# Token mixing on VectorE, one bilinear form for the causal scores, and new engine orders in an attention and FFN kernel

### Which function is being tuned?

```python
x = x + attn_a(layernorm(x)); x = x + ffn(layernorm(x)); x = x + attn_b(layernorm(x)); x = x + ffn(layernorm(x))

def attn_a(x):                      # q = k = qk_w x + qk_b, 16 heads of 8
    scores = qk @ qk.T / sqrt(8) + where(hash_bit(q) == hash_bit(k), 0, -1e4)
    return softmax(scores) @ v      # the key's hash needs the longest |k| of its head over all 512 tokens

def ffn(x):
    x_prev = concat([0, x[:-1]])
    xr, xk = mu_r * x + (1 - mu_r) * x_prev, mu_k * x + (1 - mu_k) * x_prev
    return sigmoid(xr @ W_r.T) * (relu(xk @ W_k.T) ** 2 @ W_v.T)

def attn_b(x):
    Q, K, V = x @ Wq.T + bq, x @ Wk.T + bk, x @ Wv.T + bv
    return softmax(where(causal, Q @ K.T / sqrt(128), -inf)) @ V
```

### What was edited?

- `REST`: the mixing of `F1` and `F2` goes to VectorE (`f_step`, `f_mix`) in all units but the last, a single tile.
- The causal scores become a bilinear form. `c_form` multiplies Wq and Wk once; `c_q` makes the normalized tile times that form, and its product with the normalized tiles themselves is the score. The key product `c_k`, its evacuation and `kb` are gone. The key's bias term rides in one more column of `c_v`; `c_bias` and a small addition fold it into the exp's bias, as the diff has it.
- The causal mask is no product of TensorE any more: VectorE adds it while it takes the row extreme (`tensor_tensor_reduce`), writing the masked scores to SBUF, where ScalarE's exp reads them.
- The longest key of a head is found by VectorE over the token products and one transpose (`pre_long`), not by a product over all tokens. The parts of the hash that need only the dots go ahead (`pre_dot`).
- Copies, relu, squares and residual additions (`FLEX`) can stand on any of up to three engines, by the lists; squares go to ScalarE behind the last pair.
- The order of all four lists is new; five scores buffers become six, warm-up products go from 9 and 2 to 7, 1 and 1, and one more group of heads is selected by TensorE and not fetched by DMA. The loads are regrouped.

```diff
-WARM_UP, WARM_MORE = 9, 2
-E_BUFS = 5
+WARM_UP, WARM_MORE = 7, 1
+E_BUFS = 6
...
+FLEX = {"xt": "scalar", "relu": "scalar", "sq": "vector", "add": "vector", "cx": "scalar", "cq": "scalar", "cv": "scalar", "pt": "scalar"}
...
-REST = [(0, 0, 2, ("F1",)), (0, 2, 2, ()), (1, 0, 2, ("F1", "F2")), (1, 2, 1, ("F2",)), (1, 3, 1, ("F1", "F2"))]
+REST = [(0, 0, 2, ()), (0, 2, 2, ()), (1, 0, 2, ()), (1, 2, 1, ()), (1, 3, 1, ("F1", "F2"))]
...
+pre_norm:2 pre_v:0 pre_dot:0 pre_sel:1 pre_n2:0 pre_xn:2 pre_long:0 pre_sel:2 pre_turn:2 pre_len:0 pre_sel:3 pre_bits:0
...
+f_step:F2.1 c_rec:3.2 f_mix:F2.1 c_pv:3.2 c_rec:4.3 f_norm:F2.3 f_step:F2.2 f_aggr:F2.3 f_mix:F2.2 f_xn:F2.3 c_pv:4.3
+f_norm:F2.4 f_v:F2.0 f_aggr:F2.4 f_step:F2.3 f_mix:F2.3 f_xn:F2.4 f_v:F2.1 add:F2.1 f_v:F2.2 add:F2.2 f_v:F2.3 add:F2.3
+f_v:F2.4 add:F2.4
...
-SELECTS = [(0, 0, 0, 2), (0, 0, 2, 2), (0, 1, 0, 4)]
-HI_AT, LO_AT = (0, 1, 4), (2, 3)
-FETCHED = [(0, 2), (0, 3)] + [(1, q) for q in range(NQ)]
+SELECTS = [(0, 0, 0, 2), (0, 0, 2, 2), (0, 1, 0, 4), (0, 2, 0, 4)]
+FETCHED = [(0, 3)] + [(1, q) for q in range(NQ)]
...
                 elif name == "pre_n2":
                     b = step[1]
-                    by_head = free_bank(pe, plan, step, 1)
-                    keep_busy(step, by_head)
+                    to = free_bank(pe, plan, step)
+                    keep_busy(step, to)
                     pe.wait_ge(HA.sq_ready, pieces_through(b))
-                    nc.tensor.matmul(by_head[0:HEADS, 0:L], n2_of[:], qk_sq[:, b, :], start=True, stop=True).then_inc(HA.rows_summed, 1)
-                    to = free_bank(pe, plan, step)
                     for t in range(T):
                         last = nc.tensor.matmul(to[:, t * HEADS:(t + 1) * HEADS], qk_sq[:, b, t * P:(t + 1) * P], n2_of[:],
                                                 start=True, stop=True)
                     last.then_inc(HA.n2_summed, 1)
+                elif name == "pre_long":
+                    b = step[1]
+                    to = free_bank(pe, plan, step)
+                    pe.wait_ge(HA.token_max_ready, b + 1)
+                    nc.tensor.transpose(to[0:HEADS, 0:P], n2_longest[:, b, :], ident[:]).then_inc(HA.rows_summed, 1)
...
-                elif name in ("c_q", "c_k"):
+                elif name == "c_form":
+                    to = free_bank(pe, plan, step)
+                    pe.wait_ge(rest_loaded, 16)
+                    pe.wait_ge(bound_loaded, 16)
+                    nc.tensor.matmul(to[:, 0:VB], rest_in[:, WQB:WQB + P], rest_in[:, WKB:WKB + VB], start=True, stop=True)
+                    nc.tensor.matmul(to[:, VB:VB + 1], rest_in[:, WKB:WKB + P], bound_in[:, BQ:BQ + 1], start=True, stop=True)
+                    nc.tensor.matmul(to[:, VB + 1:VB + 2], bound_in[:, BQ:BQ + 1].broadcast_to((P, P)), bound_in[:, BK:BK + 1],
+                                     start=True, stop=True).then_inc(form_summed, 1)
+                elif name == "c_q":
                     u = plan.rest[step[1]]
                     to = free_bank(pe, plan, step)
-                    pe.wait_ge(CA.xT_ready, u.i + 1)
-                    weights, done = (WQB, CA.q_summed) if name == "c_q" else (WKB, CA.k_summed)
-                    nc.tensor.matmul(to[:, 0:u.width], rest_in[:, weights, :], xT_b[:, u.b, u.cols], start=True, stop=True).then_inc(done, 1)
+                    pe.wait_ge(form_ready, 1)
+                    pe.wait_ge(*ready(plan, CA.xt_by, ("cx", u.i)))
+                    nc.tensor.matmul(to[:, 0:u.width], rest_in[:, FORM:FORM + P], xT_b[:, u.b, u.cols], start=True,
+                                     stop=True).then_inc(CA.q_summed, 1)
                 elif name == "c_v":
                     u = plan.rest[step[1]]
                     to = free_bank(pe, plan, step)
-                    pe.wait_ge(CA.xT_ready, u.i + 1)
+                    pe.wait_ge(form_ready, 1)
+                    pe.wait_ge(*ready(plan, CA.xt_by, ("cx", u.i)))
                     for n, t in enumerate(u.ts):
-                        last = nc.tensor.matmul(to[:, n * P:(n + 1) * P], xT_b[:, u.b, t * P:(t + 1) * P], rest_in[:, WVB, :],
+                        last = nc.tensor.matmul(to[:, n * VB:(n + 1) * VB], xT_b[:, u.b, t * P:(t + 1) * P], rest_in[:, BKB:BKB + VB],
                                                 start=True, stop=True)
                     last.then_inc(CA.v_summed, 1)
                 elif name == "c_score":
                     u, t = plan.rest[step[1]], step[2]
                     to = free_bank(pe, plan, step)
-                    pe.wait_ge(CA.q_ready, u.i + 1)
-                    pe.wait_ge(CA.k_ready, u.i + 1)
-                    if u.i == 0 and t == 0:
-                        pe.wait_ge(causal_ready, 1)
-                        pe.wait_ge(ident_bf_ready, 1)
-                    nc.tensor.matmul(to[:, 0:(t + 1) * P], qb[:, u.b, t * P:(t + 1) * P], kb[:, u.b, 0:(t + 1) * P], start=True, stop=False)
-                    nc.tensor.matmul(to[:, t * P:(t + 1) * P], ident_bf[:], causal_bf[:], start=False, stop=True).then_inc(CA.scores, 1)
+                    pe.wait_ge(*ready(plan, CA.q_by, ("cq", u.i)))
+                    nc.tensor.matmul(to[:, 0:(t + 1) * P], qb[:, u.b, t * P:(t + 1) * P], xT_b[:, u.b, 0:(t + 1) * P], start=True,
+                                     stop=True).then_inc(CA.scores, 1)
...
+        def evacuate(eng, me, plan, step):
+            name = step[0]
+            if name in ("xt", "relu"):
+                N, u = FFN[step[1]], plan.rest[step[2]]
+                turned = name == "xt"
+                frm = bank_of(plan, (("f_turn" if turned else "f_k"),) + step[1:])[:, 0:u.width]
+                to = xt(N, u) if turned else act_k[:, u.b, u.cols]
+                eng.wait_ge(N.turned if turned else N.k_summed, u.i + 1)
+                done = (N.xt_by if turned else N.relu_by)[me]
+                if me == "vector":
+                    work = nc.vector.tensor_copy(to, frm) if turned else nc.vector.tensor_scalar_max(to, frm, 0.0)
+                else:
+                    work = nc.scalar.copy(to, frm) if turned else nc.scalar.activation(to, frm, ACT.Relu)
+                work.then_inc(done, 1)
...
+            elif name == "sq":
+                N, u = FFN[step[1]], plan.rest[step[2]]
+                eng.wait_ge(*ready(plan, N.relu_by, ("relu",) + step[1:]))
+                kept = act_k[:, u.b, u.cols]
+                if me == "scalar":
+                    work = nc.scalar.activation(kept, kept, ACT.Square)
+                else:
+                    work = (nc.vector if me == "vector" else nc.gpsimd).tensor_tensor(kept, kept, kept, ALU.mult)
+                work.then_inc(N.act_by[me], 1)
...
-                    nc.scalar.activation(prob[:, t, 0:(t + 1) * P], bank_of(plan, step)[:, 0:(t + 1) * P], ACT.Exp,
-                                         bias=neg_max[:, u.b, t:t + 1], accum_out=sums[:, u.b, t:t + 1]).then_inc(CA.exp_done, 1)
+                    nc.scalar.activation(prob[:, t, 0:(t + 1) * P], prob[:, t, 0:(t + 1) * P], ACT.Exp, scale=-1.0,
+                                         bias=exp_bias[:, u.b, t:t + 1], accum_out=sums[:, u.b, t:t + 1]).then_inc(CA.exp_done, 1)
...
+        def hash_dots(ch, b, dot):
+            ad, e = key[:, b, 0], key[:, b, 4]
+            ch.inc(nc.vector.scalar_tensor_tensor(ad, dot, -1.0, dot, ALU.mult, ALU.max))
+            ch.inc(nc.vector.tensor_scalar(hq[:, b, 0], dot, 0.0, None, ALU.is_ge))
+            ch.inc(nc.vector.tensor_scalar(hq[:, b, 1], dot, 0.0, None, ALU.is_lt))
+            ch.sync()
+            ch.inc(nc.vector.tensor_tensor(e, ad, dot, ALU.mult))
+            ch.mark("dots", b)
...
+                elif name == "c_bias":
                     u = plan.rest[step[1]]
-                    dve.wait_ge(CA.k_summed, u.i + 1)
-                    nc.vector.tensor_scalar(kb[:, u.b, u.cols], bank_of(plan, step)[:, 0:u.width], bound_in[:, BK:BK + 1], None,
-                                            ALU.add).then_inc(CA.k_ready, 1)
+                    dve.wait_ge(*ready(plan, CA.v_by, ("cv", u.i)))
+                    nc.vector.tensor_scalar(key_bias[:, u.b, u.tslice], vb[:, u.b, u.tslice, 0], form_bias[:, 1:2], None,
+                                            ALU.add).then_inc(CA.bias_ready, 1)
                 elif name == "c_score":
                     u, t = plan.rest[step[1]], step[2]
                     dve.wait_ge(CA.scores, u.done(t))
-                    nc.vector.tensor_reduce(neg_max[:, u.b, t:t + 1], bank_of(plan, step)[:, 0:(t + 1) * P], AX_X, ALU.max,
-                                            negate=True).then_inc(CA.max_ready, 1)
-                elif name == "c_pturn":
+                    if u.i == 0 and t == 0:
+                        dve.wait_ge(causal_ready, 1)
+                    if u.b > 0:
+                        dve.wait_ge(CA.p_turned, t + 1)
```

(148 more changed lines are left out.)

348 lines of the change are left out of this document (160 added, 188 removed).

### What did one profiled run look like?

The page is one execution under the profiler, slowest core; times in us unless marked ns, Lnnn a source line. Parts: engine busy times, 40 slices in busy tenths (PEclk is TensorE's granted clock), DMA queues, the critical chain, the costliest instruction groups (busy, mean ns, idle before and its releaser), DMA issues.

```text
span 120.5 us, 3207 instructions; the slowest of 8 cores (118.8 to 120.5 us)
## 1 busy us (share of the span) xinstructions
PE 110.7 (92%) x1145; PEld 64.8 (54%) x1145; DVE 79.3 (66%) x306; ACT 88.6 (74%) x154; POOL 24.7 (20%) x39
## 2 busy tenths in 40 slices
PE   6759978899999999999999999999989999999980
PEld 2133463234535454573543445477568798689960
DVE  2465998602403387596649849649688999899880
ACT  4125889798997999998999799997426775574520
POOL 3244350500000002027000400400631107204300
PEclk9995999999999999999999999999999999999999
DMA  2982612302502221000000000000000000000131
GB/s 55 185 189 101 179 44 69 99 10 70 153 19 94 96 91 56 5 0 0 5 0 0 5 3 0 0 5 0 5 0 0 3 0 0 5 3 0 46 107 34
DMA packets 4770, 5.24 MB, mean 43 GB/s; under 512 B 400, under 2 KB 4240, under 8 KB 4752
## 3 DMA queue, kind: packets, MB, share of 16 engines
q1 hardware_dynamic: 4752, 5.01, 15.1%
HBM read 3.17 MB, written 1.84 MB: 42 GB/s over the span
## 4 chain that ended last, share of the span: by engine, by line
PE 67%; DVE 10%; ACT 8%; issue 6%; DMA 3%; POOL 2%; SPq 1%; DVEq 0%; ACTq 0%
PE banks L737 18%; PE banks L718 10%; ACT e_buf L914 6%; PE banks L834 4%; PE banks L801 3%; DMA x_all<-x 3%; PE banks L819 3%; PE banks L789 3%; DVE xn L567 3%; PE banks L659 2%; PE banks L635 2%; PE banks L750 2%; PE banks L826 2%; PE banks L681 2%; PE banks L678 2%
## 5 line engine op out<-in xcount | busy, mean ns | idle before, releaser
L914 ACT ACTIVATE e_buf<-banks 128x1024 f32<-128x1024 f32 x64 | 61.4, 1030 | 5.1 <-PE banks L718 4.8
L737 PE MATMUL banks<-e_buf,v_aug 128*32 128x256 f32 x512 | 33.4, 384 | 0.7 <-POOL v_aug L575 0.6
L560 POOL TENSOR_TENSOR rstd<-mean_var,minus_half 128x2 f32<-128x2 f32 (+2 forms) x18 | 12.3, 688 | 74.7 <-DVE mean_var L973 74.7
L737 PEld LDWEIGHTS banks<-e_buf,v_aug 128*32 128x32 f32 x512 | 13.8, 109 | 13.2 <-issue 6.0
L718 PE MATMUL banks<-q,k 32*128 32x256 f16 x256 | 19.4, 273 | 1.2 <-DVE q L1046 0.8
L718 PEld LDWEIGHTS banks<-q,k 32*128 32x128 f16 x256 | 6.2, 92 | 17.1 <-ACT e_buf L914 11.8
L1100 DVE COPY u_sb<-banks 128x512 f32<-128x512 f32 x8 | 5.5, 687 | 12.1 <-PE banks L737 12.1
L567 DVE TENSOR_SCALAR xn<-x_all,mean_var,rstd 128x128 f32<-128x128 f32 x32 | 11.2, 410 | 3.1 <-POOL rstd L560 2.8
L966 DVE BATCH_NORM_STATS2 stats<-x_all 128x6 f32<-128x128 f32 x32 | 7.7, 281 | 3.0 <-DMA x_all<-x 2.8
L635 PE MATMUL banks<-ident,xn 128*128 128x128 f32 x32 | 6.7, 287 | 1.1 <-DVE xn L567 1.0
L1113 DVE SCALAR_TENSOR_TENSOR w_sel<-banks,hq 128x16 f32<-128x16 f32 x16 | 2.0, 167 | 7.6 <-PE banks L750 7.6
(11 more groups left out here) (135 smaller groups left out, 185.8 us busy)
## 6 DMA issues: line engine op xcount, KB each, us to landing
halves_dram<-hi SPq DMA_DIRECT2D x6, 128.0 KB, 2.3
k<-halves_dram SPq DMA_DIRECT2D x6, 128.0 KB
q<-halves_dram SPq DMA_DIRECT2D x6, 128.0 KB
halves_dram<-lo SPq DMA_DIRECT2D x4, 128.0 KB, 2.5
rest_in<-w_rest SPq DMA_DIRECT2D x1, 448.0 KB, 7.3
out<-x_all SPq DMA_DIRECT2D x3, 128.0 KB, 1.9
attn_in<-w_attn SPq DMA_DIRECT2D x1, 277.0 KB, 5.7
x_all<-x SPq DMA_DIRECT2D x2, 128.0 KB, 3.4
```

The costliest lines, as they stand in the source:

```text
L560: nc.gpsimd.tensor_tensor(rstd[:, N.i, b, tiles], mean_var[:, N.i, b, tiles, 1], minus_half[:, 0:len(ts)], ALU.pow).then_inc(N.pow_ready, 1)
L737: last = nc.tensor.matmul(to[32 * h:32 * h + 32, at * u.width:(at + 1) * u.width], v_aug[:, u.b, kt, q * HQ + h, :], e_buf[:, n % E_BUFS, ...
L914: nc.scalar.activation(e_buf[:, n % E_BUFS, 2 * pair:2 * pair + 2, :], s_buf[pair], ACT.Exp, scale=SCALE_A / SPLIT ** 2).then_inc(HA.exp_d ...
```

### How long did it take before?

| | before |
|---|---|
| measured time | 123.15 us (median) |
| profiled execution | 122.28 us, span of its slowest core 120.5 us |
| TensorE busy | 110.7 us (92%) |
| ScalarE busy | 88.6 us (74%) |
| VectorE busy | 79.3 us (66%) |
| GpSimd busy | 24.7 us (20%) |
| chain that ended last | TensorE 67%, VectorE 10%, ScalarE 8%, issue 6%, DMA 3% |

### What was predicted before the run?

TensorE was taken to bound the kernel where the change acts. Gains of 1.2 us near the start, 2.0 between the pairs and 1.5 behind them sum to 4.7 us, leaving 118.4 us, between 115.6 and 121.6 us.

### Did it help?

Faster: a run takes 1.2% less time than it did.

The changed kernel takes 121.68 us (median of 4), the kernel before 123.25 us beside it: a ratio of 0.988, 95% interval 0.985 to 0.990. It is faster by 1.2%, where 118.4 us was forecast, and lies just above the forecast range. A time here is the median of all executions; in some of them part of the cores is disturbed and the kernel runs some per cent longer, so kernels are compared by the ratio, which leaves those executions out.

The account below looks back on a forecast made before the run.

Parts of the forecast that it names:

- 1.2 us gained near the start: Near the start, a chain of small VectorE operations behind the norms: dropping the row product and taking dots early saves 1.2 us.
- the row product: TensorE's product for the norms, 1.02 us for each sequence; removing it was to take 2.0 us off TensorE.
- 2.0 us gained between the pairs: Between the pairs, ScalarE's exps are nearly as tight as TensorE, so 2.0 of 3.5 us were counted.
- the prediction's discount: Between the pairs: only 2.0 of 3.5 us counted, as ScalarE's exps are nearly as tight as TensorE.
- 1.5 us gained behind the pairs: Behind the pairs, VectorE's work stays about even and nearly bounds, so 1.5 of TensorE's 2.3 us come through.
- The rival, a masked reduction that makes VectorE the bound behind the pairs: Masked reduction takes twice the old time, about 3 us extra; kernel ends at 122.5 us, no change (within 2%: 0.18).

### Why was the prediction wrong?

**The cause of the outcome.** The kernel gained 1.2% and not 4%, since GpSimd's addition of the value bias was moved behind its norm of the second sequence. There it meets VectorE's four normalizations, which then take 3.1 us; one of them lasts 2.53 us and not 0.33. Those four stand in VectorE's list ahead of the rest of the hash, and TensorE waits 2.0 us for them and then runs at half the clock. With that one step put back, and nothing else, the changed kernel took 118.97 us, 0.968 of the kernel before (0.959 to 0.976), and not 0.988. The same move alone, made in the kernel before, cost 1.4% (ratio 1.014, 1.005 to 1.022).

**The step that failed: 1.2 us gained near the start.** The prediction took the row product and the early dots out of the hash chain and summed no further; it put the new place of GpSimd's steps at nothing, without a reason. Measured to the first value product, the head became 2.3 us longer (21.65 to 23.95 us, medians of the cores), and 3.6 us on the slowest core. The kernel before had already shown the hint in its own chain: four normalizations that take 0.33 us each alone stood there with 1.57 us, with GpSimd's memset beside them. A step that is stretched by a neighbour is a reason to read that neighbour's list in the diff. With the bias addition early the head came back to 21.5 us.

**Even so the head gained nothing.** With the bias addition put back the first value product starts 0.15 us earlier than in the kernel before, although the first exp starts 2 us earlier. Part of what takes the rest back is the memset, which still holds up the normalizations (1.9 us for the four). With the memset moved ahead of them too, the four took 1.1 us, and on the four cores whose exps start by 10.7 us the first value product came at 20.65 us, 1.0 us earlier than in the kernel before. What is still missing from the 2 us was not taken apart; the new order also puts the second sequence's projections ahead of the first value product.

**How the loss splits.** With the waiting TensorE filled by nine warm-up products its granted clock stayed at 1.00 (2.4 GHz) while the normalizations were as slow as before; the kernel took 120.22 us, 0.976 of the kernel before. By the first value product about 0.9 us of the 2 us between the bad and the good head is the low clock and 1.1 us the hold-up. The times would give the clock 1.5 us, within their noise.

**2.0 us gained between the pairs: more came, but it doesn't test the sum.** The stretch from the first to the last value product fell from 64.2 to 61.4 us. TensorE bounds there, and the mixing counts in full: given back to it, 1.74 us by the durations of its products, it made that stretch 1.7 us longer (61.2 to 62.9). So the prediction's discount, from 3.5 us of work to 2.0 for the nearness of the exps on ScalarE, doesn't hold for the mixing. But the 2.8 us are not all work taken away. The new order also moves the second sequence's projections, 2.3 us of TensorE's products, out of this stretch into the head, which the prediction didn't count. Head and middle together are the fair measure: with the bias addition early the last value product starts at 82.6 us and not at 85.9, 3.3 us earlier, and 1.2 + 2.0 us were forecast. In the change as it was it starts at 85.35 us, 0.55 us earlier.

**1.5 us gained behind the pairs: right in direction, 0.75 to 1.25 us of it came.** The stretch from the last value product to the end fell from 33.95 to 32.7 us, and to 33.2 us when the head is good; why these two differ is open. VectorE is near its limit beside TensorE there. Giving TensorE back 1.3 us of mixing in the last FFN, which takes three operations each for two units from VectorE, left the stretch at 33.1 us: TensorE went from 9.6 to 10 us busy in ten, VectorE from 9.4 to 7.6. Moving the mixing in the last FFN is therefore worth nothing here; what shortened this stretch is in the rest of the change, which was not taken apart.

**The rival, a masked reduction that makes VectorE the bound behind the pairs: wrong in its price.** It had the masked reduction, with its written output, at twice the old one's time. It costs the same: the reduction of 512 columns took 689 ns before, and the masked one, of 512 columns too,

```profile
L1315 DVE CUSTOM_DVE_ANT_0 prob<-banks,causal_bf 128x512 f32<-128x512 f32 x2 | 1.4, 688 | 0.0
...
L1323 DVE SCALAR_TENSOR_TENSOR exp_bias<-neg_max,key_bias 128x1 f32<-128x1 f32 x6 | 1.3, 220 | 0.6
```

takes 688 ns; a small read of the accumulator (82 ns), which the prediction's sum left out, and the bias step (220 ns) come on top. The rival was right that VectorE comes near its limit there. The time ended near its 122.5 us for another reason, the bias addition.

With the bias addition early the three stretches give -0.15, -3.0 and -0.75 us, 3.9 us in all, of the 4.7 us forecast. The head gave 1.05 us less than its term and the middle 1.0 us more, which is at least in part the work that was moved from one to the other.

### What carries over to other kernels?

When an order list changes, read all engines' lists, the idle ones too: GpSimd was busy for 23% of this span, and one of its steps in the wrong place cost 2% of the kernel. Look for VectorE operations whose longest time is a multiple of their shortest (2534 against 330 ns); the view of one line shows minimum, median and maximum, and what ran on GpSimd in that window is the suspect. Where two engines were both above 9.4 us busy in ten, as in the last 33 us here, work moved from one to the other moved nothing. And a stretch between two marks gets shorter as well when work is moved across a mark: compare the order lists before its gain is put down to work that is gone.

### What did the runs show of the hardware?

- VectorE's `TENSOR_SCALAR` from SBUF to SBUF on 128x128 f32 is held up by GpSimd. With GpSimd idle the four took 338 to 346 ns each; beside a memset of 1.60 us the longest took 1.1 to 1.3 us; beside an addition of 1.27 us with the memset queued behind it, 2.53 us. So the hold-up ran over two GpSimd instructions, and was not a slower rate: two were held until 0.1 us after the memset's end, and the two behind them took 0.33 us. The Trainium skill, page "SBUF — State Buffer", section "Who interferes with whom", names `tensor_scalar` among the operations that can take the port pair shared with GpSimd, says that the pair is an exclusive lock held for an instruction, and that the loser fully blocks; the trace agrees that the held operation stands still, but its wait lasted over two instructions and not one. That the port pair is what it waits for is not shown apart by a run here.
- TensorE's granted clock went from 1.00 to 0.51 behind a wait of 2.0 us that ended at 16.96 us, in a stretch (14 to 18 us) where it had been busy for half the time, and eight products of 144 columns then took 2.08 us in place of 1.14. With the wait at 0.79 us, or filled with warm-up products, it stayed at 1.00. The Trainium skill, page "TensorE: Matmul & The Clock Gate", section "What's actually happening", gives 1.2 GHz to an idle array and 2.4 GHz to a busy one; the trace agrees with both levels.
- The start differs from core to core. In the changed kernel the first exp starts at 10.4 to 10.8 us on six cores and at 13.1 and 13.4 us on two, on which the first two products of the projection, of 256 columns, took 1.22 us together and not 0.70 to 0.86. These two are the slowest cores of the run (119.6 and 119.7 us, the others 117.5 to 119.0). The same start shows on two cores (13.1 and 13.2 us, 1.22 us) when the bias addition is early and the mixing is back on TensorE, and on none with the bias addition early alone, so it comes and goes between executions. Whether the fewer warm-up products have a part in it was not tried.
